# Graph attention: gathered edges in five parts, three mask buffers, weighting ahead of the first group, row in two loads

## The diff under test

The gathered edges of a group are handled in five parts of four tiles: one-hot, step, split and sums of part i stand at units 4 to 8 (5 to 9 on TensorE) of the next group, each with semaphore counts of its own, and the gathers of a part are counted apart. Masks and steps have three buffers in place of two, which leaves the ring of gathered rows with 28 places instead of 34; the buffer of the weighting now lies over that of the edge masks. Four of the seven chunks are weighted before the first split of group 0, the others behind its first three chunks. The row of destination terms is loaded in two parts, the first three blocks and the rest. `GQ = 4` only names what was written as 4.

```diff
-                sp.dma_start(row[:], line_dram.rearrange("(a b) p -> a (b p)", a=1).partition_broadcast(P)).then_inc(row_in, 16)
+                line_all = line_dram.rearrange("(a b) p -> a (b p)", a=1)
+                for part in (slice(0, ND * P), slice(ND * P, NP)):
+                    sp.dma_start(row[:, part], line_all[:, part].partition_broadcast(P)).then_inc(row_in if part.start == 0 else rest_in, 16)
...
+            NV = 3
+            EP = 4
+            NEP = -(-(GT + 1) // EP)
...
-            NRT = n_acc + n_more
+            NRT = min(n_acc + n_more, 2 * GT)
...
-            steps = ring("steps", [P, 2, ND, MB, P], mybir.dt.bfloat16)
+            steps = ring("steps", [P, NV, ND, MB, P], mybir.dt.bfloat16)
...
-                    for c in range(PC):
+                    def keep(c):
                         sp.wait_ge(low_ready, 2 * c + 2)
                         sp.wait_ge(col_ready, 1)
                         sp.dma_start(wtab[c * PH * P:(c + 1) * PH * P, :].rearrange("(k p) f -> p k f", p=P),
                                      wh_bits[:, c * PH:(c + 1) * PH, :]).then_inc(table_out, 16)
-                        read(NS + c)
-                    for g in range(NS + PC, NQA * PC):
+                    for c in range(AHEAD):
+                        keep(c)
+                    for c in range(AHEAD, PC):
+                        read(NS + c - AHEAD)
+                        keep(c)
+                    for g in range(NS + PC - AHEAD, NQA * PC):
                         read(g)
...
                             if i >= NRT:
-                                pool.wait_ge(edges_used, (i - NRT) // GT + 1)
+                                pool.wait_ge(edges_used, (i - NRT) // GT * NEP + (i - NRT) % GT // EP + 1)
                             pool.indirect_dma_start(edge_row(i).bitcast(I32), None, wtab,
                                                     bass.IndirectOffsetOnAxis(ap=gpairs[:, j, t, 0:1].bitcast(U32), axis=0)
-                                                    ).then_inc(edge_got[j % 2], 16)
+                                                    ).then_inc(edge_got[t // EP][j % 2], 16)
...
-                        if s >= 2:
-                            dve.wait_ge(mask_used, s - 1)
+                        if s >= NV:
+                            dve.wait_ge(mask_used, s - NV + 1)
...
-                    def edge_onehot(j):
-
+                    def edge_split(j, i):
+
+                        n = j * NEP + i
                         if j:
-                            dve.wait_ge(edges_used, j)
-                        nc.vector.tensor_tensor(edge_rest, ..., ALU.is_equal).then_inc(edge_hot, 1)
-                    def edge_split(j):
-                        dve.wait_ge(edge_hot, j + 1)
-                        dve.wait_ge(edge_stepped, j + 1)
-                        nc.vector.tensor_tensor(edge_pos, edge_rest, edge_step, ALU.min).then_inc(edge_pos_ready, 1)
-                        ...
+                            dve.wait_ge(edges_used, n - NEP + 1)
+                        two = slice(i * EP // 2, (i + 1) * EP // 2)
+                        nc.vector.tensor_tensor(edge_rest[:, two], ..., ALU.is_equal).then_inc(edge_hot, 1)
+                        dve.wait_ge(edge_hot, n + 1)
+                        dve.wait_ge(edge_stepped, n + 1)
+                        nc.vector.tensor_tensor(edge_pos[:, two], edge_rest[:, two], edge_step[:, two], ALU.min).then_inc(edge_pos_ready, 1)
+                        ...
...
+                    def weigh_on(c):
+
+                        for k in range(2):
+                            low(c, k)
+                            if c + 1 < PC:
+                                weigh(c + 1, k)
+
+                    for c in range(AHEAD):
+                        weigh_on(c)
...
                     for q in range(NQA):
                         for c in range(PC):
-                            if q == 0:
-                                low(c, 0)
-                                ...
-                            split(q, c, 0)
-                            if c == 0 and q:
-                                take_second(q - 1)
-                            split(q, c, 1)
+                            for k in range(NU):
+                                split(q, c, k)
+                                m = c * NU + k
+                                if q and m == 1:
+                                    take_second(q - 1)
+                                if q and 4 <= m < 4 + NEP:
+                                    edge_split(q - 1, m - 4)
                             if q:
                                 finish(q - 1, c)
-                                if c == 1:
-                                    edge_onehot(q - 1)
-                                if c == 3:
-                                    edge_split(q - 1)
+                            elif c + AHEAD < PC:
+                                weigh_on(c + AHEAD)
...
                     for q in range(NQA):
-                        for c in range(PC):
-                            for k in range(NU):
-                                unit_sums(q, c, k)
-                            if c == 4 and q:
-                                edge_sums(q - 1)
+                        for m in range(NM):
+                            unit_sums(q, m // NU, m % NU)
+                            if q and 5 <= m < 5 + NEP:
+                                edge_sums(q - 1, m - 5)
...
-                            if q and 2 <= m < 7:
-                                edge_steps(q - 1, 4 * (m - 2), 4 * (m - 1))
-                            if q and m == 11:
+                            if q and 4 <= m < 4 + NEP:
+                                edge_steps(q - 1, m - 4)
+                            if q and m == 12:
                                 root(q - 1)
                                 load(q)
```

More of the change, by code:

```diff
@@ L28 @@
 GT = 19
+ND = 3
+GQ = ND + 1
 QP = 4
@@ L69, in build @@
     NPAN = NB
-    NJ = (NB - 1) // 4
+    NJ = (NB - 1) // GQ
     NQG = -(-NB // 4)
@@ L523, in _ @@
                     firsts = firstf[:].rearrange("p q h -> p (q h)")
-                    link(nc.vector.tensor_tensor(room_row[:], firsts[:, 4:4 * NJ + 1:4], firsts[:, 3:4 * NJ:4], ALU.subtract))
+                    link(nc.vector.tensor_tensor(room_row[:], firsts[:, GQ:GQ * NJ + 1:GQ], firsts[:, GQ - 1:GQ * NJ:GQ], ALU.subtract))
                     link(nc.vector.tensor_reduce(worst[0:1, 3:4], room_row[:], AX.X, ALU.max))
@@ L534, in _ @@
                     link(nc.vector.tensor_scalar(fast[:], mx[0:1, 0:1], 0.5, None, ALU.is_lt))
-                    nc.vector.tensor_scalar(gidx[:], bank[3][:, P + 3:P + 4 * NJ:4], lane[:, 0:1], None, ALU.add)
+                    nc.vector.tensor_scalar(gidx[:], bank[3][:, P + GQ - 1:P + GQ * NJ:GQ], lane[:, 0:1], None, ALU.add)
                 @block.tensor
@@ L1013, in _ @@
                                 nc.vector.tensor_tensor(gdl[:, :, 0:GT], gpairs[:, :, :, 1],
-                                                        base[:, 3:4 * NJ:4].unsqueeze(2).to_broadcast([P, NJ, GT]), ALU.subtract)
+                                                        base[:, GQ - 1:GQ * NJ:GQ].unsqueeze(2).to_broadcast([P, NJ, GT]), ALU.subtract)
                                 nc.vector.tensor_copy(gdl[:, :, GT:GT + 1], lane[:, 1:2].unsqueeze(1).to_broadcast([P, NJ, 1]))
@@ L1457, in build @@
                                                           sm("line_stored"))
-            row_in = sm("row_in")
+            row_in, rest_in = sm("row_in"), sm("row_rest_in")
             line_dram = nc.dram_tensor("a_dst_line", [NB, P], F32).ap()
@@ L1525, in build @@
             WR = 4 * HE + 2
-            ND = 3
+            NV = 3
+            EP = 4
+            NEP = -(-(GT + 1) // EP)
             EDGE_TILES = GT + 1
             NQA = NJ + 1
-            n_piece, n_mask, n_hot = NS * ND * PH * P, 2 * 2 * ND * MB * P, EDGE_TILES * P
+            n_piece, n_mask, n_hot = NS * ND * PH * P, NV * 2 * ND * MB * P, EDGE_TILES * P
             n_acc = 2 * NP // WR
@@ L1533, in build @@
             at = n_piece
-            masks = room16[:, at:at + n_mask].rearrange("p (v k s b n) -> p v k s b n", v=2, k=2, s=ND, b=MB)
+            masks = room16[:, at:at + n_mask].rearrange("p (v k s b n) -> p v k s b n", v=NV, k=2, s=ND, b=MB)
             at += n_mask
+            tmp = shared[:, at // 2:at // 2 + 2 * PH * D].rearrange("p (v b f) -> p v b f", v=2, b=PH)
             edge_rest = room16[:, at:at + n_hot].rearrange("p (t n k) -> p t n k", n=P, k=2)
@@ L1541, in build @@
             n_more = (2 * P * NCC - at) // WR
-            NRT = n_acc + n_more
-            assert NRT >= GT and 2 * at + 4 * 2 * PH * D <= 4 * P * NCC
+            NRT = min(n_acc + n_more, 2 * GT)
+            assert GT <= NRT <= 2 * GT and EP * NEP == EDGE_TILES and 2 * 2 * PH * D <= 2 * n_hot
             acc16 = acc[:].bitcast(F16)
```

(116 more changed lines are left out.)

3 lines of the change are left out of this document (removed).

## The computation

```python
def reference(x, src, dst, edge_attr_32, ...):      # x 6250x128, 106250 edges sorted by dst
    edge_index = jnp.stack([src, dst])
    x = _layernorm(x + _L0_gnn_ref(x, edge_index, edge_attr_32, Wm, bm))   # three message layers
    x = _layernorm(x + _L1_gnn_ref(x, edge_index, W, att_src, att_dst, bias))
    return x

def _L1_gnn_ref(x, edge_index, W, att_src, att_dst, bias):
    h = x @ W
    a_src, a_dst = h @ att_src, h @ att_dst
    src, dst = (edges and one more loop for each node)
    e = jax.nn.leaky_relu(a_src[src] + a_dst[dst], 0.2)
    e_exp = jnp.exp(e - segment_max(e, dst)[dst])
    denom = segment_sum(e_exp, dst)
    return segment_sum((e_exp / denom[dst])[:, None] * h[src], dst) + bias
```

## Baseline

| | |
|---|---|
| median of 3 runs (lowest, highest) | 1870.23 us (1869.83, 1873.13) |
| the profiled execution's own time | 1876.09 us |
| its span in the trace | 1874.3 us |
| busy: TensorE, VectorE, ScalarE, GpSimd | 88%, 62%, 49%, 20% |
| dense products of the attention, L1841 | 350.5 + 417.6 us busy in the matmuls' records |
| gathers, L1640 | 168, 1186 ns each |
| steps, L1898 | 637, 590 ns each, idle before them 119.8 us |

### Profiler output for the unedited kernel

How to read it: one execution, slowest core, us unless ns; L and a number is a source line. 1 busy time by engine, 2 the same in 40 slices (tenths; PEclk the granted TensorE clock), 3 DMA queues, 4 the chain that set the end, 5 groups by cost and what they waited for, 6 DMA issues and landing times. The chain is left out here.

```text
span 1874.3 us, 30929 instructions
## 1 busy us (share of the span) xinstructions
PE 1654.3 (88%) x11427; PEld 1126.8 (60%) x11427; DVE 1159.1 (62%) x2275; ACT 909.8 (49%) x1787; POOL 381.1 (20%) x334
## 2 busy tenths in 40 slices
PE   5499999999997999999899999954489989999995
PEld 4387777777774444444444444433477777777773
DVE  7899999999994110101223333338478887777775
ACT  3377777777774000000211111116388877777674
POOL 6222200000000000000000000000465554445550
PEclk9699999999998999999899999977789999999997
DMA  4166556556556888885688988718556665556541
GB/s 131 58 234 247 220 223 244 219 223 243 226 216 234 293 268 259 257 254 181 236 286 275 284 274 264 226 48 277 172 179 193 195 189 169 170 184 188 173 145 41
DMA packets 192866, 393.58 MB, mean 210 GB/s; under 512 B 11578, under 2 KB 171784, under 8 KB 186081
## 3 DMA queue, kind: packets, MB, share of 16 engines
q1 hardware_dynamic: 140612, 306.33, 48.0%
q0 software_dynamic: 19424, 66.16, 11.7%
q10 hardware_dynamic: 32700, 19.37, 3.4%
HBM read 296.88 MB, written 94.92 MB: 209 GB/s over the span
## 5 line engine op out<-in xcount | busy, mean ns | idle before, releaser
L1189 PE MATMUL wide<-l_piece,l_x_hi 128*128 128x512 f16 (+1 forms) x1274 | 462.4, 370 | 7.6 <-DMA l_piece<-counts 7.6
L1191 PE MATMUL wide<-l_piece,l_x_lo 128*128 128x512 f16 (+1 forms) x1274 | 461.9, 370 | 0.0
L1841 PE MATMUL wide<-att_wh,shared 128*128 128x258 f16 x1274 | 350.5, 287 | 99.1 <-DVE shared L1719 94.3
L1841 PE MATMUL bank<-att_wh,shared 128*128 128x258 f16 x2352 | 417.6, 283 | 0.0
L1640 POOL DMA_INDIRECT acc<-weighted_rows,edge_pairs x168 | 199.2, 1186 | 957.1 <-DMA weighted_rows<-att_wh 780.1
L793 ACT CAST count_stage<-wide 128x784 f16<-128x784 f32 x392 | 318.1, 813 | 141.0 <-PE wide L744 139.2
L1898 ACT ACTIVATE att_steps<-feat,att_steep_src 128x384 bf16<-128x384 f32 (+1 forms) x637 | 324.0, 590 | 119.8 <-DVE shared L1719 115.8
L758 PE MATMUL bank<-zs,count_stage 128*128 128x256 f16 x2401 | 333.8, 273 | 0.0
L1841 PEld LDWEIGHTS bank<-att_wh,shared 128*128 128x128 f16 x2352 | 238.2, 101 | 37.8
L758 PEld LDWEIGHTS bank<-zs,count_stage 128*128 128x128 f16 x2401 | 230.8, 97 | 26.1
L744 PE MATMUL wide<-shared 128*128 128x196 f16 x1568 | 206.8, 254 | 31.7 <-DVE shared L670 23.6
(11 more groups left out here) (250 smaller groups left out, 1509.7 us busy)
## 6 DMA issues: line engine op xcount, KB each, us to landing
l_piece<-counts SPq DMA_DIRECT2D x168, 896.0 KB, 4.9
counts<-count_stage SPq DMA_DIRECT2D x49, 1568.0 KB, 7.0
shared<-counts SPq DMA_DIRECT2D x84, 672.0 KB, 4.3
weighted_rows<-att_wh SPq DMA_DIRECT2D x7, 906.5 KB, 5.8
table_h<-l_hrow ACTq DMA_DIRECT2D x12, 264.0 KB, 3.5
l_piece<-counts SPq DMA_DIRECT2D x14, 224.0 KB, 2.5
feat<-a_dst_line SPq DMA_DIRECT2D x1, 3136.0 KB, 11.3
shared<-in_x ACTq DMA_DIRECT2D x12, 256.0 KB, 4.7
```

The costliest lines, as they stand in the source:

```text
L1189: nc.tensor.matmul(bank[v][:, 0:n * P], x_hi[:, blk_h, :], moving, start=(blk_h == 0), stop=False)
L1191: mm = nc.tensor.matmul(bank[v][:, 0:n * P], x_lo[:, blk_h, :], moving, start=False, stop=(blk_h == NB - 1))
L1841: mm = nc.tensor.matmul(bank[2 * (d + 1) + kind][:, 0:2 * HE], masks[:, s % 2, kind, d, h, :], wh[:, b, kind * 2 * HE:(kind + 1) * 2 * HE] ...
```

## On the chip

Run time went down by 4.9%.

| | before | after |
|---|---|---|
| median (lowest, highest) | 1871.68 us (1869.83, 1877.98) | 1781.14 us (1780.12, 1783.51) |
| ratio, 95% interval | | 0.9512 (0.9487 to 0.9538) |
| span in the trace | 1874.3 us | 1778.4 us |

The kernel is 90.5 us faster by the medians, and the spans of the two profiled executions differ by 95.9 us. Most of this difference comes from the kernel before: its profiled execution took 1876.09 us, 4.4 us above its median, at a mean granted clock of 0.942. Over the eight executions of this kernel beside the first experiments the time rises as that clock falls, from 1864.8 us at 0.951 to 1877.8 us at 0.941.

The account below looks back on a forecast made before the run. The prediction took the wait for the first gathers and the full groups' period, with TensorE's need as floor, as the losses: 1870 - 27 (group 1) - 38 (ten groups) - 1 (end) = 1804 us, range 1789 to 1826.

Parts of the forecast that it names:

- the smaller ring should not bind: Gathered rows: a ring of 28 rows instead of 34 is released in parts and should not hold anything up.
- I take 39.5 us: Ten full groups behind group 1: period falls from 43.3 to 39.5 us, 10 x 3.8 = 38 us less.
- The floor of 37.2 us: Full groups: TensorE's own need in a group, 334 matmuls at 4.46 / 40 = 0.11 us, makes 37.2 us.
- 1 to 2 us at each group's end: Full groups: three buffers and spread edges let TensorE run on but for 1 to 2 us at each group's end.
- Small VectorE operations cost about 1 us and are off the path: Full groups, at each group's end: the smaller VectorE operations add about 1 us, not on the path.
- Group 1, 27 us forecast: Wait for the first gathers: group 1's end moves from about 1398 to 1371, 27 us less.
- the early table: Start of the attention stage: weighting four chunks ahead sends the table's last store out near 1311 instead of 1324.
- Group 0 still ends near 1331: Group 0: first split moves from 1280.4 to about 1290, later chunks run at TensorE's pace, end stays near 1331.
- The row in two loads gives nothing, as VectorE is weighting then: Start of the attention stage: loading the row of destination terms in two parts gains nothing.
- The end changes little, 1 us: End of the kernel, behind the ten full groups: 1 us less.

Follow-up runs that it names:

- the first experiments: Follow-up runs made from the changed kernel; the first listed puts masks and steps back in two buffers, 1797.14 us.

## Review

### Why the prediction was wrong in size, and what the runs showed

The forecast was 1804 us, range 1789 to 1826; measured were 1781.1 us against 1871.7. Direction and places were right; the gain was 90.5 us instead of 66. The traces differ by 95.9 us, and the shares below are taken from them. A full group is one of the ten like groups 2 to 11, its period the time from one group's end to the next; the lump is the edge work of a group in one piece, the parts are the five pieces of the change.

**Main cause.** TensorE is fed without a gap through ten like groups and group 1. In the ten groups the period fell from 43.3 to 37.3 us, 60 of the 95.9 us; group 1, in which TensorE had waited 24.9 us while the first gathers came, gives 29; the last group and the finish give 8, and group 0 takes 1.6 back. Before, VectorE split the edges of a whole group in one piece of 3 us, TensorE used up two buffers of masks and waited (36.3 us for VectorE in ten groups). Behind such a wait its granted clock fell to 0.50 for up to 6 us: seven of the ten groups show a mean clock of 0.92 or 0.96, three kept 1.00 after waits as long, and the matmuls of the ten groups took 23.8 us more than after. After, no wait is longer than 0.3 us and the mean clock in those groups is 1.00 (2.4 GHz). The Trainium skill says in "TensorE: Matmul & The Clock Gate", section "What's actually happening", that the slow clock is the default state and that activity releases the engine from it; the trace agrees in that the clock fell in a wait and came back after about 6 us of matmuls.

**Parts or third buffer?** The forecast credited both together. They stand in for each other:

| edges | buffers | ring | period us |
|---|---|---|---|
| one lump | 2 | 34 | 43.3 (before) |
| five parts | 2 | 28 | 38.7 |
| one lump | 3 | 34 | 38.6 |
| five parts | 3 | 28 | 37.3 (after) |
| one lump | 3 | 28 | 45.1 |

Either alone brings 4.7 of the 6.0 us: a smaller piece keeps VectorE away for less time, a third buffer lets TensorE live through it. The second of the two adds only about 1.35 us. The first row is the kernel before itself; it also places the edge steps and the taking of the second halves one or two units earlier, which no run took by itself. "Third buffer" means one more for the masks and one more for ScalarE's steps, and no run parts these two. Before, VectorE also waited 14.2 us in the ten groups for ScalarE's steps, so a part of what the third buffer brings may be ScalarE running further ahead.

The ring of gathered rows matters beside it. The third buffer takes the memory of six rows, and with the lump those rows are worth 6.4 us in each group (1884.1 us for the kernel with 28 rows, 1815.1 with 34), as 10 of the 19 gathers of a group can then start only after the lump's sums. So the third buffer with the lump and 28 rows would have been a small loss against 1871.7 us. With the parts, whose places come free part by part, ScalarE has no wait for gathers in the ten groups: the forecast that the smaller ring should not bind held. The 34 rows of that run stood in memory that was free, so the third buffer with the lump was also to be had at 1815.1 us; the parts took it to 1781.1.

**"I take 39.5 us" for the period.** This is the step that failed: it makes 22.4 of the 29.9 us by which the traces' gain exceeds the forecast one. The floor of 37.2 us (334 matmuls at 4.46 / 40 us) was right, and it was a floor at full clock. The forecast put 1 to 2 us at each group's end on top of it, and the rest up to 39.5 us, 0.3 to 1.3 us, had no named source. Measured is 37.3 us. TensorE's wait at the group's end is 0.3 us; the trace of before had this wait already (TensorE waits for ScalarE's reading, 3.1 us in ten groups), unchanged by the change. The loss of clock before, 23.8 of the 60.4 us, the forecast did not name; it was contained only in the distance to the floor.

**Small VectorE operations cost about 1 us and are off the path.** It held: three operations of about 1.47 us became fifteen of about 0.42, VectorE is busy 353.3 us instead of 339.2 in the ten groups, 1.4 us more in each, and TensorE's wait for VectorE is gone. For twelve more operations that is 0.12 us each. The Trainium skill says in "Perfetto Trace Analysis", section "Optimizing Scalar/DVE Operations", that where these engines aren't saturated but cause bubbles on others, "breaking up instructions may allow work to be completed sooner". The trace agrees: with the parts and only two buffers TensorE waited 7.3 us for VectorE in 350 us, against 36.3 us in 433 us before.

**Group 1, 27 us forecast.** It held in size (29.2 us) and in its events: the last store of the table was forecast near 1311 us and went out at 1312.9, the gathers near 1318 and started at 1319.2. The forecast gave one price for the early table and for the first edges needing 4 gathered tiles and not 19. With one chunk weighted ahead and the edges in parts, group 1 takes 45.9 us; with four ahead but one lump (three buffers, 34 rows), 53.1; with both, 37.4; before, 66.6. The table's 8.5 us are the smaller share beside the parts' 15.7 us, each taken with the other in place.

**"Group 0 still ends near 1331."** It ended at 1332.2. Weighting four chunks first does delay the first split, from 1280.4 to 1290.1 us, and TensorE's pace behind it makes up for nearly all of it.

**"The row in two loads gives nothing, as VectorE is weighting then."** Wrong: ScalarE makes the first step in front of the casts that the weighting needs, so its 4.0 us wait for the whole row holds up VectorE too. With the row in one load the kernel takes 1784.2 us instead of 1781.1.

**"The end changes little, 1 us."** Wrong by 7 us. The last group has one dense block where the others have three, so less work hides the edges, and the lump stood in the chain as a piece. The chain of before from 1843 us on (start us, duration us, what):

```profile
1844.93 1.40 DVE shared L1737
...
1846.49 1.28 issue
...
1851.43 5.35 PE wide L1861 x40
1856.78 2.88 PE wide L1841 x25
```

and of after, where the edge sums have left the chain, which runs through ScalarE's steps and small pieces of VectorE:

```profile
1758.23 0.44 DVE shared L1748
...
1759.42 0.98 ACT att_steps L1913 x3
...
1763.46 1.42 PE wide L1856 x11
```

The stretch takes 43.8 us before and 35.9 after. With the lump put back beside three buffers (34 rows) it takes 40.0 us, so the parts are worth 4.1 us there; with two buffers beside the parts it takes 36.8, so the third buffer is worth 1.0. The forecast's 1 us had no reason of its own beside it.

### What to carry to other kernels

When the floor of the bottleneck engine in a repeating stage can be computed from its own pitch, the busy time of every other engine stays below it (VectorE's was 35.3 of 37.3 us here) and the change gives them enough buffers, forecast the floor plus the waits that the trace shows and the change leaves, not a round margin. A long piece of work on a feeding engine can be cured by cutting it or by one more buffer; count the two once, not twice, and look at what the buffer takes its memory from. A wait that seems harmless also holds up whatever stands behind it on the same engine: here casts stood behind a step that waited 4.0 us for a load.

### What the runs showed of the hardware

- A wait of TensorE of 3.02 us was followed by about 6 us at a granted clock of 0.50 (1.2 GHz), so there a wait of 3 us cost nearly 6. Waits as long (3.06, 3.02 and 3.55 us) in three of the ten full groups left the mean clock at 1.00, and the groups took 41.5 to 42.0 us instead of 43.2 to 44.6. In the kernels whose waits stayed at 1.4 us or less in the full groups, the mean clock was 1.00.
- GpSimd's gathers of 128 rows come 1.25 us apart at best (0.95 us and 0.30 us of issue) and about 1.5 us apart amid other traffic: 19 of them fill more than half of a group of 37 us. With the lump and 28 places, ScalarE waited up to 5.5 us in a group for gathers that had to begin late.
